# Two buffers instead of three for the gathered token rows of a mixture-of-experts stage

## What was changed

The third buffer of `xs` is gone: tile i uses buffer i modulo 2. The fetch of tile i's rows therefore waits for the transposes and the score weights of tile i-2 (before: i-3), and it stands 14 steps later in GpSimd's order in all three slots: C's rows at 0, the next S's rows at 9, the next B's rows at 40. C's rows now come after S's third weight part (-13) and the adds of the previous B (-4), and directly ahead of C's first weight part (7); the next S's rows come after that part and ahead of C's second; the next B's rows have the same neighbours as before. What is allocated after the buffer moves to other addresses.

```diff
@@ -78,14 +78,14 @@
     "S": {
         "turn": -29, "u0": 6, "u1": 8, "act": 35, "down0": 58, "V.xl": -31, "V.gate0": -2, "V.gate1": 18, "V.sl": 32,
         "V.w0": -25, "V.w1": -10, "V.w2": 27, "A.xh": -35, "A.sig": 12, "A.sh": 34, "A.w0": -28, "A.w1": -17,
-        "A.w2": 12, "A.sc0": 68, "G.x": -97, "G.w0": -49, "G.w1": -48, "G.w2": -13, "G.add": 52,
+        "A.w2": 12, "A.sc0": 68, "G.x": -83, "G.w0": -49, "G.w1": -48, "G.w2": -13, "G.add": 52,
     },
     "B": {
         "turn": -15, "u0": 34, "u1": 39, "u2": 45, "u3": 53, "down0": 92, "down1": 99, "V.xl": 11, "V.gate0": 32,
         "V.gate1": 35, "V.gate2": 40, "V.gate3": 51, "V.act0": 36, "V.act1": 41, "V.act2": 56, "V.act3": 58,
         "V.al0": 44, "V.al1": 57, "V.al2": 70, "V.al3": 72, "V.w0": 8, "V.w1": 11, "V.w2": 52, "A.xh": -4,
         "A.us0": 43, "A.us1": 44, "A.us2": 56, "A.us3": 58, "A.ah0": 47, "A.ah1": 54, "A.ah2": 68, "A.ah3": 70,
-        "A.w0": -6, "A.w1": 12, "A.w2": 49, "A.sc0": 92, "A.sc1": 96, "G.x": -66, "G.w0": -30, "G.w1": -16,
+        "A.w0": -6, "A.w1": 12, "A.w2": 49, "A.sc0": 92, "A.sc1": 96, "G.x": -52, "G.w0": -30, "G.w1": -16,
         "G.w2": 23, "G.add": 88,
     },
     "C": {
@@ -93,7 +93,7 @@
         "V.gate1": 70, "V.gate2": 73, "V.gate3": 86, "V.act0": 72, "V.act1": 79, "V.act2": 85, "V.act3": 89,
         "V.al0": 80, "V.al1": 85, "V.al2": 92, "V.al3": 94, "V.w0": 31, "V.w1": 34, "V.w2": 86, "A.xh": 21,
         "A.us0": 74, "A.us1": 77, "A.us2": 84, "A.us3": 90, "A.ah0": 80, "A.ah1": 85, "A.ah2": 92, "A.ah3": 95,
-        "A.w0": 24, "A.w1": 37, "A.w2": 85, "A.sc0": 113, "A.sc1": 115, "G.x": -14, "G.w0": 7, "G.w1": 16, "G.w2": 45,
+        "A.w0": 24, "A.w1": 37, "A.w2": 85, "A.sc0": 113, "A.sc1": 115, "G.x": 0, "G.w0": 7, "G.w1": 16, "G.w2": 45,
         "G.add": 116,
     },
 }
@@ -400,7 +400,6 @@
         ys = [sb(top, f"ys{i}", [128, D]) for i in range(2)]
         ww = [sb(top, f"ww{i}", [128, 2]) for i in range(3)]
         pw = sb(top, "pw", [128, 2, NE])
-        xs.append(sb(top, "xs2", [128, 2, RW]))
         oh16 = [sb(top, f"oh16{i}", [128, 128], F32R) for i in range(2)]
         b18 = sb(top, "b18", [128, NT, NS + 1])
         ohG = sb(top, "ohG", [128, NT, NS])
@@ -412,7 +411,7 @@
 
         def xs_loads(i):
 
-            return 16 * sum(len(rows(j)) for j in range(i % 3, i + 1, 3))
+            return 16 * sum(len(rows(j)) for j in range(i % 2, i + 1, 2))
 
         def over_weights(P):
 
@@ -655,9 +654,10 @@
                 return bank[4 + u % 2]
 
             def turn_x(i):
+                p = i % 2
                 for r in rows(i):
-                    P.wait_ge(S_(f"d_xs{i % 3}"), xs_loads(i))
-                    turn(turn_bank(("x", i, r)), xs[i % 3][:, r, :], 4).then_inc(S_("x_turned"), 1)
+                    P.wait_ge(S_(f"d_xs{p}"), xs_loads(i))
+                    turn(turn_bank(("x", i, r)), xs[p][:, r, :], 4).then_inc(S_("x_turned"), 1)
 
             def bank_of_tile(i, u):
 
@@ -1087,9 +1087,9 @@
                     e.tensor_tensor(xl[p][:, :, r * 128:(r + 1) * 128], bank[k].rearrange("p (c n) -> p c n", c=4),
                                     xh[p][:, :, r * 128:(r + 1) * 128].bitcast(F32), ALU.subtract).then_inc(S_("x_lo"), 1)
                 n = len(rows(i))
-                P.wait_ge(S_(f"d_xs{i % 3}"), xs_loads(i))
-                e.tensor_copy(ti[:, 2 * i:2 * i + n], xs[i % 3][:, 0:n, 520]).then_inc(S_("ti"), 1)
-                e.tensor_tensor(pw[:, 0:n, :], xs[i % 3][:, 0:n, 512:520], ohE[:, i, :].unsqueeze(1).to_broadcast([128, n, NE]),
+                P.wait_ge(S_(f"d_xs{p}"), xs_loads(i))
+                e.tensor_copy(ti[:, 2 * i:2 * i + n], xs[p][:, 0:n, 520]).then_inc(S_("ti"), 1)
+                e.tensor_tensor(pw[:, 0:n, :], xs[p][:, 0:n, 512:520], ohE[:, i, :].unsqueeze(1).to_broadcast([128, n, NE]),
                                 ALU.mult).then_inc(S_("pw"), 1)
                 if KIND[i] == "S":
                     if i == 0:
@@ -1420,15 +1420,15 @@
 
             def fetch_x(i):
                 P.wait_ge(S_("gx_set"), 1)
-                P.wait_ge(S_("x_turned"), RI[max(i - 2, 0)])
-                P.wait_ge(S_("pw"), i - 2)
+                P.wait_ge(S_("x_turned"), RI[max(i - 1, 0)])
+                P.wait_ge(S_("pw"), i - 1)
                 over_attention(P)
                 P.wait_ge(S_("d_dump"), 16)
                 for t in range(2):
                     P.wait_ge(S_(f"d_sc{t}"), 32 * B)
                 for r in rows(i):
-                    e.indirect_dma_start(xs[i % 3][:, r, :], None, hs, bass.IndirectOffsetOnAxis(ap=gx[:, 2 * i + r:2 * i + r + 1], axis=0)
-                                         ).then_inc(S_(f"d_xs{i % 3}"), 16)
+                    e.indirect_dma_start(xs[i % 2][:, r, :], None, hs, bass.IndirectOffsetOnAxis(ap=gx[:, 2 * i + r:2 * i + r + 1], axis=0)
+                                         ).then_inc(S_(f"d_xs{i % 2}"), 16)
 
             def fetch_w(i, part):
                 src = (wga, wgb, wd)[part]
```

## The program it belongs to

```python
x = x + xattn(layernorm(x), ctx, ...)            # 16 heads
h = layernorm(x).reshape(2048, 512)
logits = h @ router_weight.T + router_bias
top_vals, top_idx = top_k(logits, 2); top_w = softmax(top_vals)
scores = zeros_like(logits).at[rows, top_idx].set(top_w)
gate_up = einsum('th,ehj->etj', h, gate_up_proj) + gate_up_proj_bias
gate, up = minimum(gate_up[..., ::2], 7), clip(gate_up[..., 1::2], -7, 7)
act = (up + 1) * gate * sigmoid(1.702 * gate)
expert_out = einsum('eti,eih->eth', act, down_proj) + down_proj_bias
x = x + einsum('te,eth->th', scores, expert_out)
```

## The kernel as it stood

| | |
|---|---|
| three runs | 921.29, 924.09, 925.04 us; median 924.09 us |
| profiled execution | 924.09 us, its span 922.3 us |
| granted TensorE clock, mean | 0.942 of full |
| busy: TensorE, VectorE, ScalarE, GpSimd | 813.1, 638.0, 431.8, 365.2 us |
| transfers | 160.51 MB, mean 174 GB/s |

### Profiler output for the unedited kernel

One profiled execution on the slowest core, in us unless ns is written; L12 is line 12 of the kernel. 1 busy time (PEld: TensorE's weight loads), 2 busy tenths in 40 slices (PEclk: granted clock), 3 DMA queues, 4 the chain that ended last, 5 costly groups with the idle time before them and its releaser, 6 DMA issues.

```text
span 922.3 us, 16319 instructions
## 1 busy us (share of the span) xinstructions
PE 813.1 (88%) x6494; PEld 634.0 (69%) x6494; DVE 638.0 (69%) x1274; ACT 431.8 (47%) x646; POOL 365.2 (40%) x337
## 2 busy tenths in 40 slices
PE   4889799897997989979866389999999999999995
PEld 3556667566675666756634288888888797979783
DVE  5655655646556566564574598988978788888892
ACT  4433343333333334333350166576666666666752
POOL 2112132321323203232121534747575775667432
PEclk9989999899998999989986599999999999999998
DMA  8094036161261612714410676878787876978753
GB/s 309 27 300 163 2 110 215 59 214 53 98 227 59 202 65 84 242 59 169 189 70 0 224 256 190 252 250 246 229 277 209 261 233 207 294 204 265 216 163 68
DMA packets 48461, 160.51 MB, mean 174 GB/s; under 512 B 5123, under 2 KB 5507, under 8 KB 38786
## 3 DMA queue, kind: packets, MB, share of 16 engines
q0 software_dynamic: 21232, 99.79, 34.5%
q1 hardware_dynamic: 27154, 59.69, 18.9%
HBM read 104.19 MB, written 57.10 MB: 175 GB/s over the span
## 4 chain that ended last, share of the span: by engine, by line
PE 48%; DMA 13%; DVE 11%; POOL 10%; issue 8%; ACT 8%; POOLq 0%; SPq 0%; DVEq 0%; ACTq 0%
DMA raw<-in_wga,wx 9%; PE bank L543 7%; POOL out L1450 6%; PE bank L453 6%; PE bank L479 5%; PE bank L480 5%; PE bank L481 5%; DVE el L1028 4%; PE quad L504 4%; ACT pt L1232 3%; PE quad L524 3%; POOL xs L1430 2%; PE bank L446 2%; PE bank L448 2%; PE bank L447 2%
## 5 line engine op out<-in xcount | busy, mean ns | idle before, releaser
L1255 ACT ACTIVATE eh<-raw 128x2048 fp32r<-128x2048 f32 x72 | 137.2, 1911 | 83.6 <-DMA raw<-in_wga,wx 67.2
L1028 DVE TENSOR_TENSOR el<-raw,eh 128x2048 fp32r<-128x2048 f32 x72 | 164.6, 2287 | 14.0 <-ACT eh L1255 13.3
L685 PE MATMUL quad<-xh,eh 128*128 128x256 f32 x480 | 138.7, 289 | 2.2 <-DVE el L1028 2.2
L687 PE MATMUL quad<-xh,el 128*128 128x256 f32 x480 | 136.2, 284 | 0.0
L686 PE MATMUL quad<-xl,eh 128*128 128x256 f32 x480 | 135.5, 282 | 0.0
L855 DVE TENSOR_REDUCE mx<-quad 128x8 f32<-128x2048 f32 x32 | 73.3, 2291 | 55.3 <-PE quad L504 55.3
L1450 POOL DMA_INDIRECT out<-ys,ti x39 | 88.3, 2264 | 57.4 <-ACT ys L1343 38.6
L685 PEld LDWEIGHTS quad<-xh,eh 128*128 128x128 f32 x480 | 91.0, 190 | 2.4 <-issue 2.4
L686 PEld LDWEIGHTS quad<-xl,eh 128*128 128x128 f32 x480 | 91.8, 191 | 0.0
L687 PEld LDWEIGHTS quad<-xh,el 128*128 128x128 f32 x480 | 90.7, 189 | 0.0
L1232 ACT ACTIVATE pt<-quad 128x2048 f32<-128x2048 f32 x32 | 60.1, 1879 | 36.8 <-PE quad L528 36.8
(11 more groups left out here) (231 smaller groups left out, 1968.0 us busy)
## 6 DMA issues: line engine op xcount, KB each, us to landing
hs<-wh SPq DMA_DIRECT2D x16, 2084.0 KB, 15.4
xt<-in_x SPq DMA_DIRECT2D x8, 512.0 KB, 5.5
cr<-in_ctxT SPq DMA_DIRECT2D x8, 512.0 KB, 4.1
xb<-in_x SPq DMA_DIRECT2D x8, 512.0 KB, 6.1
out<-xb SPq DMA_DIRECT2D x16, 256.0 KB, 2.0
pt<-in_w SPq DMA_DIRECT2D x3, 1024.0 KB, 6.1
raw<-in_wgb SPq DMA_DIRECT2D x1, 1028.0 KB, 8.3
pt<-in_w SPq DMA_DIRECT2D x4, 256.0 KB, 6.0
```

The source lines that it names most:

```text
L685: e.matmul(o, lh, xh[p][:, c, :], start=c == 0, stop=False)
L687: done = e.matmul(o, ll, xh[p][:, c, :], start=False, stop=c == C - 1)
L1028: e.tensor_tensor(wl[p][:, part, :], raw[part][:, 0:GW], wh[p][:, part, :].bitcast(F32), ALU.subtract).then_inc(S_(f"e_lo{part}"), 1)
L1255: e.activation(wh[p][:, part, :], raw[part][:, 0:GW], ACT.Copy).then_inc(S_(f"e_hi{part}"), 1)
```

## Expected

TensorE was taken to bound the expert stage. Six C tiles at 6 us (some 5 idle, 1 for the clock) make 36 us, less some 3 us of small waits: 924 + 33 = 957 us, 940 to 968 in 8 of 10 cases.

## On the chip

Change in run time: +1.5%.

The changed kernel takes 938.22 us (four executions, 937.57 to 939.95), the kernel before 924.57 us on the same chip (921.29 to 929.38): ratio 1.0146, 95% interval 1.0099 to 1.0194, slower by about 13.7 us. The profile is of an execution of 931.86 us, shorter than all of the timed ones, with a span of 930.1 us; it holds 7.8 us of the loss.

What follows compares the result with a forecast made beforehand.

Steps and rivals of the forecast that it cites:

- the order on GpSimd: Expert stage: C's row fetches stand behind the B tile's two adds, rows come at about 686 us, TensorE idles.
- the earlier-reading waits: Waits written into the row fetch for buffer i-2: harmless, as it has been read long before.
- TensorE is the limit: Expert stage: a group of three tiles takes about 49.6 us and TensorE hardly waits in it.
- 5 us of wait in each of six groups: TensorE ready for the C tile at about 681 us, rows at about 686: some 5 us idle, six C tiles.
- the forecast landing at 686 us: C's second row fetch starts near 681.6 us and lands 4.3 us after issue: both rows there at about 686.
- the way to the other side: B adds ready sooner or rows landing faster, there by 681: kernel stays at 924 us; within 0.5% had chance 0.09.
- The clock term: TensorE after each wait: matmuls at the lower clock, 0.41 us against 0.28, for about 3 us; 1 us added.
- The give-back: TensorE: some 3 us of small waits vanish in the idle time, taken off the 36 us.

Runs made afterwards that it cites:

- the order alone: The kernel before with its three buffers kept and only the 14 later steps of all three row fetches: 939.24 us, ratio 1.0166.

## Review

### Why the direction was right and the size wrong

**The main cause.** The loss comes from the order on GpSimd: the fetches of the C tile's rows (C is the second 256-row tile of a group of three) stand behind the adds of the tile before it, B, come too late, and TensorE waits for rows at each C tile. With the three buffers kept and only the steps moved, the kernel took 939.24 us (ratio 1.0166); the changed kernel with that one fetch put back ahead of the adds took 926.98 us (1.0043), and its waits for C rows were gone. The profile of the changed kernel has six such waits, 11.2 us in sum, where the one before has none. This step was forecast and held.

**The waits for a buffer are free at the new steps.** The prediction called the earlier-reading waits harmless because what follows on GpSimd waits for a later event anyway. The kernel with three buffers at the new steps was no faster than the changed one, so this held; at the old steps it would not have: two buffers there took 950.36 us, with GpSimd waiting 27.8 us for VectorE's reads.

**"TensorE is the limit" was wrong.** The prediction read this from TensorE's small waits. With every row transpose done twice, five groups of the kernel before held 8.3 us more TensorE work and took 244.21 us instead of 245.05. The chain of work that ends last in the kernel before, from 600 to 830 us, lies for 28.0% in the landing of first weight parts, for 15.9% in GpSimd's adds and for 11.4% in VectorE's splitting of weights. One group took 46.70 us with TensorE busy throughout; in each of the four after it, of 49.2 to 49.9 us, TensorE was idle for 2.0 to 2.7 us.

**The step that failed: 5 us of wait in each of six groups.** It measured 1.9 us in the mean in the profiled execution (0.62 to 3.80) and 2.2 us with the order alone. The 5 us were formed by keeping the adds at the clock time they had before. But before, the adds ended 9.2 us after TensorE had begun the B tile's second down projection, `down1` (677.96 against 668.77), late because ScalarE waited for a weight part first; TensorE needs 12.0 us from there to the C transposes. In the changed kernel TensorE is held up at each C tile; weights and adds then have time to catch up, which is read from the distances: in five groups of six they have drawn closer to it. For one, in the group at 672 us the adds ended 6.2 us after `down1` had begun, and the rows were there after 13.4 us, not the 17.2 us that the forecast landing at 686 us implies. Of these 3.9 us the adds make 3.0, the landing (3.65 us after the second issue, taken as 4.3) 0.65.

In the other groups it is alike. In six groups of the kernel before the adds ended 7.9 to 9.8 us after `down1` had begun. In the six of the changed kernel they ended 6.18, 6.65, 6.17, 6.65, 8.53 and 6.67 us after it, and the waits for rows were 1.19, 2.19, 1.34, 0.62, 3.80 and 2.04 us; in the fourth the first row fetch took 1.01 us instead of about 3. Ahead of the 8.53 ScalarE had waited 2.87 us for a weight part. With the order alone one group had the old distance, 9.2 us, ScalarE late again, and its wait was 4.41 us, near the 5 us forecast. So in the short case the adds were indeed released by TensorE's output, as the prediction said, but it took the distance of the long case for all groups. It had named this as the way to the other side, adds ready sooner and rows landing faster; that came true in part.

**How often the long case comes.** This is not settled. With the transposes doubled, four executions of the changed kernel took 929.97 to 940.02 us and two took 950.33 and 954.78, with waits of 2.71 to 4.39 us in five groups of the longest. Scaling the first half of the B tile ahead of the weight part changed nothing (936.57 us, ratio 1.0151), since the second half kept its place behind it. A version with both halves ahead wasn't tried.

**The clock term.** 1 us a group was added for slower matmuls behind each wait. In the profiled execution the lower of TensorE's two clock levels followed the waits of 2.04, 2.19 and 3.80 us only (the granted clock was 0.50 in the 1.8 us behind the last, and 1.00 in the groups behind the waits of 0.62, 1.19 and 1.34 us), and TensorE's busy time in five groups grew by 0.6 us in all, not 5; with the order alone it grew by 3.6 us. The eight transposes behind the wait of 3.80 us took 1.97 us, those behind the short waits 1.09. The Trainium skill, TensorE: Matmul & The Clock Gate, section Part 1, tells of two clocks, 1.2 and 2.4 GHz, the lower one after idle time; the trace agrees, with the lower one behind the longer waits only.

**The give-back.** 3 us of small waits were forecast to vanish, and 3.0 us did: TensorE's idle time in five groups rose by 7.0 us although 10.0 us of row waits came in.

**What stays open.** The profiled execution lost 7.8 us, the median 13.7 us; the waits of the longer executions were not seen, those of the order alone (13.1 us in an execution of 935.65 us) point to more of the long kind. Nor is the cause shown of the 0.4% that two buffers and the late S and B fetches keep when C's fetch is ahead of the adds.

### What to carry to other kernels

A fetch with slack in time can still stand behind something in its engine's order: measure from the event that releases what stands ahead of it to the use of the fetched data, not from clock times of the old trace. An engine that hardly waits is not therefore the limit; doubling a small piece of its work, and comparing, tells it. And when a buffer is taken away, the steps of its fetches have to move with it, each by its own amount: moving all three slots by the same 14 steps saved some 13 us against not moving them, and one slot put 12 steps earlier again gave back some 10 of the 14 us lost.

### What the runs showed of the hardware

An indirect DMA issue on GpSimd took 0.94 us or up to 3.1 us for the same work, and the difference went with VectorE. Timelines of GpSimd and VectorE in the changed kernel; the row fetch of 2.94 us began within the second VectorE instruction shown, the weight fetch of 0.94 us within none:

```profile
672.57 0.94 POOL L1438 DMA_INDIRECT raw<-in_wd,wx  x1 [2.96 <-DVE el L1028]
...
678.84 2.94 POOL L1430 DMA_INDIRECT xs<-hs,gx  x1 [0.30 <-issue]
```
```profile
674.67 2.29 DVE L1028 TENSOR_TENSOR el<-raw,eh 128x2048 fp32r<-128x2048 f32 x1
...
678.62 2.28 DVE L1028 TENSOR_TENSOR el<-raw,eh 128x2048 fp32r<-128x2048 f32 x1
```

From 565 to 862 us the changed kernel issued 83 row and weight fetches. 21 of them took 1.84 to 3.09 us; each began while an `el<-raw,eh` ran and ended 0.81 to 0.89 us after it. The other 62 took at most 1.16 us, and none of them began within one. The Trainium skill, GPSIMD Engine Reference, section Key points, says that GpSimd shares its SBUF interfaces with VectorE and contends with VectorE instructions that have two SBUF inputs; this `el<-raw,eh` has two, and the trace agrees: the issue shown ended at 681.78, 0.88 us after the VectorE instruction had (680.90), about the length of an unhindered one.

The rows that TensorE waited for landed faster than the 5.3 us that a row fetch of the kernel before took in the median from issue to landing. In the group at 672 us they (128 x 521 words, 267 KB) were there 3.65 us after the start of a 1.00 us issue, so 2.65 us after its end; in all six waits it was 2.50 to 2.85 us from the end. The Trainium skill, DMA: Bandwidth & Descriptors, section Anatomy of one DMA, gives 2.0 us, setup included, plus the bytes at 436 GB/s for a transfer issued from GpSimd; by that page's figures the estimate is 2.6 us. The trace has this time only from the end of the issue; from its start the rows took 1.0 us longer.
